# Two layers in one kernel: the first layer's instructions in another order, the second norm's groups by time step, whole 128-row blocks and h turned between gate and up in the last layer

## The chip, the cores and the metric

The program runs on one core of a Trainium2 chip. A core has five engines that each run their own stream of instructions and meet only at semaphores: TensorE (PE in the profile, with PEld for its weight loads), VectorE (DVE), ScalarE (ACT), GpSimd (POOL) and SyncE (SP, here only an issuer of DMAs). The metric is the device time of one execution in microseconds. TensorE runs at one of two clocks, 2.4 or 1.2 GHz; the profile gives the granted clock as a share of the full one.

## The reference

Four parts follow each other, each closed by a layer norm over the 256 channels of a row. There are 4 sequences of 1024 rows, all in float32.

```python
x = layernorm(x + selective_ssm(x))     # layer 0, attention's place
x = layernorm(x + moe(x))               # layer 0, 8 experts, top 2
x = layernorm(x + long_conv(x))         # layer 1, Krylov kernel, 1024 taps
x = layernorm(x + fp4_ffn(x))           # layer 1

def selective_ssm(x):                   # depthwise conv of 4 taps, then
    proj = conv(x) @ Win + b_in         # 16 delta, 2*16 B and 2*16 C columns
    delta, B_in, C = ...                # B and C: means over pairs
    A = -exp(A_log); dA = softplus(delta) * A; A_bar = exp(dA)
    B_bar = where(|A| < eps, taylor, (A_bar - 1) / A) * B_in
    h = scan(h = A_bar * h + B_bar)     # over the 1024 steps
    return (C * h) @ Wout + b_out

def moe(x):
    probs = softmax(x @ gate_w.T + gate_b)         # top 2 of 8
    return sum(probs[e] * (relu(x @ w1[e] + b1[e]) @ w2[e] + b2[e]) for e in top2)

def fp4_ffn(x):                         # q(): blocks of 16 to E2M1 and back
    gate, up = q(x) @ q(w_gate).T, q(x) @ q(w_up).T     # 704 columns each
    return q(silu(gate) * up) @ q(w_down).T
```

## The kernel before, in words

The rows are kept as 32 tiles of 128 rows in `X`; tile i = 8 b + j is step j of sequence b. Every engine's program is written out by hand, in the order in which it runs; a wait on a semaphore (`wait_ge`) holds all that stands behind it on that engine.

**First layer, state space part.** The work comes in eight units u = 4 h + b, half h of the sequence b. TensorE turns a unit's rows (`x_turned`), ScalarE copies them out (`x_cols_in`) and makes the first tap (`first_taps`), VectorE adds the other taps (`convolve(u)`, four or six instructions of 512 columns), TensorE projects (`project(u)`, and `tap_product` for units 2 to 5, whose second tap it takes over), ScalarE moves the delta, B and C rows out (`rows_in(u)`). Per half h there follow, in a chain between VectorE and ScalarE: `soft_arg(h)` (needs the delta rows of all four units), `soft_log(h)` (exp and log on ScalarE), `soft_plus(h)`, `a_bar(h)` (exp), `scan(h)`, which ends in `scanC_ready`. TensorE then multiplies by Wout (`out_rows(j)` for step j, first half of the steps after scan 0, second half after scan 1) and adds the router's part (`logits_scan`). VectorE's `ln1_in(j)` adds x, and takes mean and variance of the step's four tiles; GpSimd's `roots` gives 1/sqrt; ScalarE applies. `stay_busy(n, bank)` is n matmuls of the identity into an unused bank, each in two passes. In VectorE's order, small operations on the Krylov companion vector `a` (`ksum`, `kanorm`, `a_1`, `vw`) stand among the first convolutions; `convolve(2)`, five tiny operations on A, `convolve(3)`, `convolve(4)`, `soft_arg(0)` follow. After the last norm step, `r_p` (router logits times 1/sqrt, one operation for each sequence) opens a chain of VectorE operations that sorts rows to experts.

**First layer, experts.** 71 slot tiles, each with `up` (L1125) and `down` (L1135) on TensorE.

**Second norm.** SyncE loads the rows back in eight groups of four tiles (L453): group g = 2 b + h holds four steps that follow each other of one sequence. `ln2_in(g)` (VectorE), `roots` (GpSimd), `ln_apply` (ScalarE, L746) and `ln2_apply` (VectorE, L1679) work by these groups. TensorE waits for four groups, runs `stay_busy(22)` (L937), waits for all eight, and starts the long convolution with `enter(0)` (L1214), which reads steps 0 to 6 of all sequences; `direct` (L1235) reads all eight steps.

**Last layer.** A software pipeline over the 32 tiles, tile(i), in each engine. h has 704 columns, five blocks of 128 and one of 64 (`FT` = 6, `FLAST` = 64). TensorE's tile(i) is, in this order: `hq_cols(i-1)` (L1305, six transposes of quantized h), `gate_up(i+1)` (L1293, 16 matmuls of 352 columns, gate first), `qx_cols(i+2)` (L1280, two transposes), `down_q(i-1)` (L1331, 12 passes of 256 columns: ten with 128 rows of weights, the last two with 64). ScalarE's tile(i): `h_evac(i-1)` (L873, L875, L876: h's copies out of PSUM), `gate_silu(i+1)` (L867), `x_evac(i+2)` (L861), `in_apply`, `out_apply(i-2)` (L897). VectorE: `h_product(i)` (L1776, waits for silu and for up), then the quantization of h and x in seven interleaved steps, then sums and variances. GpSimd: roots (L587, L589) and the last two steps of the quantization (L601, L602).

## Time and profile before

| | us |
|---|---|
| median of 3 runs (1021.54 to 1022.87) | 1022.5 |
| the profiled execution | 1021.34 |
| its span, first to last instruction | 1019.5 |
| PE busy | 966.2 (95%) |
| DVE busy | 622.5 (61%) |
| ACT busy | 426.9 (42%) |
| POOL busy | 471.1 (46%) |

By stages, on the span's clock: the state space part to about 90, the sorting to 123, the experts' tiles to about 646, the second norm to 675, the long convolution to about 722, the last layer from there to the end. PE's busy share counts the `stay_busy` matmuls too. A share of busy time is a mean over stages that are bound in different ways, so each edit is read against the stage that it stands in: its timeline, the waits that end last in it, and the chain of work. In the timelines a line gives start, duration, engine, source line, operation, tiles and shapes, the number of instructions merged in it, and in brackets the idle time before it with what ended it; the duration of merged matmuls includes the drain of the last one, so that steps are read from starts, or from the chain, which leaves the drain out.

### The profile page before, as it was taken

How to read it: one execution, taken by the hardware profiler on the slowest of the kernel's cores; microseconds unless marked ns; L12 is line 12 of the kernel's file. 1: busy time of each engine (PE TensorE's matmuls, PEld its weight loads, DVE VectorE, ACT ScalarE, POOL GpSimd, SP SyncE). 2: the span in 40 equal slices, each digit the busy share in tenths (PEclk: the TensorE clock that was granted, in tenths of full speed). 3: DMA queues.
4: the chain of work that ended last, by engine and by line, in shares of the span. 5: the costliest groups of instructions: out<-in, count | busy, mean ns of one | idle time of the engine just before them, and what ended most of it. 6: DMA issues, size and time to landing. Idle time of an engine off the chain costs nothing.

```text
span 1019.5 us, 22176 instructions
## 1 busy us (share of the span) xinstructions
PE 966.2 (95%) x6246; PEld 809.8 (79%) x6247; DVE 622.5 (61%) x1811; ACT 426.9 (42%) x1144; POOL 471.1 (46%) x625
## 2 busy tenths in 40 slices
PE   7888899999999999999999999579999999999996
PEld 4446889999999999999999999379776666666664
DVE  6778734555555555554024545331798899999985
ACT  7754643434343434343444444353223333333332
POOL 1032044434343344434344443330278888888873
PEclk9999999999999999999999999889999999999999
DMA  5059856587878898986977754640000000000000
GB/s 176 13 187 360 249 163 207 159 240 193 221 235 263 212 276 240 307 246 195 268 238 206 221 174 137 165 100 3 1 1 17 15 15 15 15 15 15 15 15 26
DMA packets 126029, 148.38 MB, mean 146 GB/s; under 512 B 52560, under 2 KB 104604, under 8 KB 125344
## 3 DMA queue, kind: packets, MB, share of 16 engines
q1 hardware_dynamic: 111288, 128.67, 40.6%
q0 software_dynamic: 13680, 19.05, 9.4%
q8 instruction: 19, 0.31, 0.1%
q10 hardware_dynamic: 1016, 0.14, 0.1%
q14 instruction: 26, 0.21, 0.1%
HBM read 120.19 MB, written 31.84 MB: 149 GB/s over the span
## 4 chain that ended last, share of the span: by engine, by line
PE 86%; DVE 6%; ACT 3%; DMA 2%; issue 1%; POOL 1%; ACTq 0%; POOLq 0%; DVEq 0%; SPq 0%
PE bank L1125 25%; PE bank L1135 24%; PE bank L1293 14%; PE bank L1331 8%; PE bank L1305 2%; PE bank L1155 1%; PE bank L1235 1%; PE bank L1224 1%; PE bank L1013 1%; PE bank L937 1%; PE bank L1243 1%; PE bank L1000 1%; DMA x_rows<-X,scatter_ids 1%; PE bank L1214 1%; PE bank L1280 1%
## 5 line engine op out<-in xcount | busy, mean ns | idle before, releaser
L1125 PEld LDWEIGHTS bank<-X,W 128*128 128x128 f32 x2272 | 264.6, 192 | 5.6 <-issue 1.3
L1125 PE MATMUL bank<-X,W 128*128 128x128 f32 x2272 | 265.4, 275 | 1.2 <-ACT X L808 1.2
L1135 PE MATMUL bank<-W,X 128*128 x1136 | 257.0, 379 | 0.7 <-DVE X L1627 0.7
L1135 PEld LDWEIGHTS bank<-W,X 128*128 128x128 f32 x1136 | 210.3, 190 | 26.8 <-issue 1.1
L539 POOL DMA_INDIRECT x_rows<-X,scatter_ids x71 | 114.3, 1610 | 248.8 <-DMA x_rows<-X,scatter_ids 101.4
L800 ACT ACTIVATE X<-bank,b1T 128x128 f32<-128x128 f32 x568 | 161.8, 368 | 92.2 <-PE bank L1125 91.6
L1627 DVE TENSOR_TENSOR X<-bank,X 128x256 f32<-128x256 f32 x71 | 30.1, 424 | 257.3 <-PE bank L1135 254.5
L1293 PE MATMUL bank<-W 128*128 128x352 f32 x512 | 157.0, 460 | 0.9 <-ACT W L861 0.9
L1616 DVE SCALAR_TENSOR_TENSOR W<-kac,W 128x64 f32<-128x64 f32 x511 | 146.1, 286 | 16.5
L1293 PEld LDWEIGHTS bank<-W 128*128 128x128 f32 x512 | 94.8, 190 | 48.8 <-ACT W L861 1.4
L813 ACT ACTIVATE X<-X 128x256 f32<-128x256 f32 x71 | 36.1, 509 | 205.2 <-DVE X L1627 205.2
L528 POOL DMA_INDIRECT X<-x_rows,gather_ids x72 | 72.7, 1009 | 60.3 <-POOL gather_ids L525 58.3
L601 POOL TENSOR_TENSOR W<-W 128x256 f32<-128x256 f32 (+1 forms) x64 | 79.6, 1244 | 43.4 <-DVE W L1752 43.4
L1331 PE MATMUL bank<-W 128*128 128x256 f32 (+1 forms) x384 | 94.6, 388 | 0.5 <-ACT W L873 0.5
L1331 PEld LDWEIGHTS bank<-W 128*128 128x128 f32 (+1 forms) x384 | 67.8, 189 | 18.3 <-issue 10.6
L897 ACT ACTIVATE X<-X,W (+1 forms) x32 | 19.2, 601 | 125.2 <-POOL W L589 125.2
L587 POOL TENSOR_TENSOR W<-W,neghalf 128x1 f32<-128x1 f32 x64 | 42.4, 663 | 56.8 <-DVE W L1730 56.8
L525 POOL COPY gather_ids<-table_id 128x1 int32 (+1 forms) x72 | 52.6, 731 | 32.8 <-DVE table_id L1601 32.8
L602 POOL TENSOR_TENSOR W<-W 128x256 f32<-128x256 f32 (+1 forms) x64 | 64.2, 1003 | 5.0
L937 PE MATMUL bank<-ident 128*128 128x128 f32 x372 | 46.9, 289 | 17.2 <-ACT X L746 16.4
L937 PEld LDWEIGHTS bank<-ident 128*128 128x128 f32 x372 | 45.9, 205 | 19.4 <-issue 16.8
L499 POOL TENSOR_TENSOR rstd<-ve,neghalf 128x4 f32<-128x4 f32 x16 | 17.4, 1090 | 68.9 <-DVE ve L1508 57.9
(254 smaller groups left out, 1145.1 us busy)
## 6 DMA issues: line engine op xcount, KB each, us to landing
W<-in_L_ffn_w SPq DMA_DIRECT2D x79, 1024.0 KB, 12.0
x_rows<-X SPq DMA_DIRECT2D x16, 512.0 KB, 8.5
X<-in_L_attn_x SPq DMA_DIRECT2D x8, 512.0 KB, 8.9
t_rows<-k_rows SPq DMA_DIRECT2D x4, 1024.0 KB, 9.0
R<-t_rows SPq DMA_DIRECT2D x4, 1024.0 KB
X<-x_rows SPq DMA_DIRECT2D x8, 512.0 KB, 7.4
out<-X SPq DMA_DIRECT2D x32, 128.0 KB, 1.7
v_rows<-W SPq DMA_DIRECT2D x3, 1024.0 KB, 10.7
```

Of the source, the lines that this page charges most:

```text
L525: nc.gpsimd.tensor_copy(gather_ids[k][:, :], table_id[:, bass.ds(t, 1)]).then_inc(s("gather_copied"), 1)
L528: pool.indirect_dma_start(out=xg[k], out_offset=None, in_=x1_rows, in_offset=bass.IndirectOffsetOnAxis(ap=gather_ids[k][:, :].bitcast(U32) ...
L539: pool.indirect_dma_start(out=x2_rows, in_=y_out[k], in_offset=None, compute_op=ALU.add, out_offset=bass.IndirectOffsetOnAxis(ap=scatter_i ...
L601: link(nc.gpsimd.tensor_tensor(w_, w_, m_, ALU.subtract))
L602: return nc.gpsimd.tensor_tensor(blocks(dst), blocks(w_), scale.unsqueeze(2).broadcast_to([P, nb, FB]), ALU.mult)
L800: last = nc.scalar.activation(hT[k][:, q, :], bank(2 + 2 * k + hb)[:, P * (q % 4):P * (q % 4 + 1)], ACT.Relu, bias=b1T[:, bass.ds(e * HT + ...
L937: nc.tensor.matmul(to[:, 0:P], ident[:, :], ident[:, :], start=True, stop=True)
L1125: last = nc.tensor.matmul(bank(2 + 2 * k + hb)[:, P * q:P * q + P], w1_cur[k][:, kt, (4 * hb + q) * P:(4 * hb + q + 1) * P], xgT[k][:, kt, ...
L1135: last = nc.tensor.matmul(bank(6)[:, 0:D], hT[k][:, q, :], W2[:, bass.ds(e * (HT * D) + q * D, D)], start=(q == 0), stop=(q == HT - 1))
L1293: last = nc.tensor.matmul(psum[m][:, half, 0:FHALF], qxT[k][:, kt, :], wguT[m][:, kt, FHALF * half:FHALF * half + FHALF], start=(kt == 0), ...
L1331: last = nc.tensor.matmul(bank(4 + k)[:, 0:D], hqT[0:w, r, :], wdnT[0:w, r, :], start=(r == 0), stop=(r == FT - 1))
L1616: V.scalar_tensor_tensor(out=vw[:, then, 1:], in0=a_1, scalar=vw[:, now, KD:KD + 1], in1=vw[:, now, 0:KD], op0=ALU.mult, op1=ALU.add).then ...
```

## The change

It has four parts.

1. State space part: `project(2)` to `project(7)` stand earlier in TensorE's order, with 18 identity matmuls in place of 24 before `out_rows(0)` and 16 in place of 10 before `out_rows(4)`; ScalarE takes `rows_in`, `soft_log(0)` and `a_bar(0)` earlier; VectorE does `convolve(2)`, (3) and (4) at once, and the companion vector's five operations behind them.
2. `r_p` is made of steps 0 to 6 before the wait for the last root, and of step 7 behind it.
3. Second norm: group g is step g of the four sequences, in the load, the statistics, the roots and both appliers; `enter(0)` waits for seven groups, and the eighth is waited for behind it.
4. Last layer: h and the down weights are padded with zeros to six whole blocks (three memsets on GpSimd), ScalarE copies the last two blocks in one instruction, TensorE's order becomes gate, h turned, up, and ScalarE takes silu ahead of h's copies.

```diff
@@ SyncE
-                sp.dma_start(X[:, 4 * g:4 * g + 4, :], x2_tiles[:, 4 * g:4 * g + 4, :]).then_inc(s(f"x_in{g}"), 16)
+                sp.dma_start(X4[:, :, g, :], x2_steps[:, :, g, :]).then_inc(s(f"x_in{g}"), 16)
@@ GpSimd, behind the last scatter
+            nc.gpsimd.memset(wdnT[FLAST:P, FT - 1, :], 0.0).then_inc(s("pool_step"), 1)
+            pool.wait_ge(s("pool_step"), 4)
+            pool.wait_ge(s("wqT_ready"), 3 * KT)
+            for k in range(2):
+                nc.gpsimd.memset(hq_wide[k][:, FI:FT * P], 0.0).then_inc(s("pool_step"), 1)
+                pool.wait_ge(s("pool_step"), 5 + k)
-                roots(g, "ln2_var", "ln2_root", lambda v: v[:, 4 * g:4 * g + 4])
+                roots(g, "ln2_var", "ln2_root", lambda v: step_rows(v, g))
@@ ScalarE, first layer
             rows_in(1)
+            rows_in(2)
             x_cols_in(6)
             first_taps(6)
-            rows_in(2)
             rows_in(3)
+            soft_log(0)
             x_cols_in(7)
             first_taps(7)
-            soft_log(0)
+            a_bar(0)
+            rows_in(4)
             act.wait_ge(s("gate_parts"), 1)
...
-            rows_in(4)
-            a_bar(0)
+            rows_in(5)
             act.wait_ge(s("woG_done"), 1)
...
-            rows_in(5)
             rows_in(6)
@@ ScalarE, last layer
-                nc.scalar.copy(hqT[:, 4, :], bank(7)[:, 0:P])
-                nc.scalar.copy(hqT[0:FLAST, FT - 1, :], bank(7)[0:FLAST, P:2 * P]).then_inc(s("hqT_ready"), 1)
+                nc.scalar.copy(hqT[:, 4:FT, :].rearrange("p k n -> p (k n)"), bank(7)[:, 0:2 * P]).then_inc(s("hqT_ready"), 1)
...
+                if ahead > 0:
+                    gate_silu(i + 1)
                 if behind > 0:
                     h_evac(i - 1)
-                if ahead > 0:
-                    gate_silu(i + 1)
@@ TensorE, first layer
             x_turned(6)
+            project(2)
             tap_product(3, True)
+            project(3)
             logits_in(0)
-            project(2)
-            project(3)
             x_turned(7)
+            project(4)
+            project(5)
             parts_turned()
-            project(4)
             logits_in(1)
-            project(5)
             parts_product()
...
-            stay_busy(24, bank(1))
+            project(6)
+            stay_busy(18, bank(1))
...
             logits_scan(0)
-            project(6)
+            project(7)
             out_rows(1)
-            project(7)
...
-            stay_busy(10, out_bank(4))
+            stay_busy(16, out_bank(4))
@@ TensorE, second norm
-            pe.wait_ge(s("x2_ready"), NT // 4)
-            pe.wait_ge(s("x2_ready_too"), 5)
+            pe.wait_ge(s("x2_ready"), CARRY)
+            pe.wait_ge(s("x2_ready_too"), sum(n < B for n in LN2_ACT[:CARRY]))
             enter(0)
+            pe.wait_ge(s("x2_ready"), TB)
+            pe.wait_ge(s("x2_ready_too"), sum(n < B for n in LN2_ACT))
@@ TensorE, last layer
-                    w = P if r < FT - 1 else FLAST
-                    last = nc.tensor.transpose(psum[3].rearrange("p a n -> p (a n)")[0:w, P * r:P * r + P],
-                                               hq[k][:, P * r:P * r + w], ident[:, :])
+                    last = nc.tensor.transpose(psum[3].rearrange("p a n -> p (a n)")[:, P * r:P * r + P],
+                                               hq_wide[k][:, P * r:P * r + P], ident[:, :])
...
-                    w = P if r < FT - 1 else FLAST
-                    last = nc.tensor.matmul(bank(4 + k)[:, 0:D], hqT[0:w, r, :], wdnT[0:w, r, :],
+                    last = nc.tensor.matmul(bank(4 + k)[:, 0:D], hqT[:, r, :], wdnT[:, r, :],
...
             def tile(i, k, ahead=2, behind=True):
+                if ahead > 0:
+                    gate_or_up(i + 1, 1 - k, 0)
                 if behind and ahead < 0:
                     hq_cols_last(i - 1, 1 - k)
                 elif behind:
                     hq_cols(i - 1, 1 - k)
                 if ahead > 0:
-                    gate_up(i + 1, 1 - k)
+                    gate_or_up(i + 1, 1 - k, 1)
                 if ahead > 1:
                     qx_cols(i + 2, k)
@@ VectorE
             convolve(2)
+            convolve(3)
+            convolve(4)
             dve.wait_ge(s("a_exp"), 1)
...
-            convolve(3)
-            convolve(4)
+            link(V.reciprocal(ksum[:, 1:2], ksum[:, 0:1]))
+            V.tensor_scalar(kanorm, kar, ksum[:, 1:2], None, ALU.mult)
+            link(V.tensor_copy(a_1, kar))
+            link(V.copy_predicated(a_1, kmask.bitcast(I32).broadcast_to([P, KD]), kanorm))
+            V.tensor_copy(vw[0:NK, 0, 1:], kac[0:NK, 0, :])
...
-            dve.wait_ge(s("ln1_var_pow"), 2 * (TB - 1) + 1)
+            dve.wait_ge(s("ln1_var_pow"), 2 * (TB - 2) + 1)
...
+            dve.wait_ge(s("ln1_var_pow"), 2 * (TB - 1) + 1)
+            link(V.tensor_tensor(bje(r_p)[:, :, TB - 1], raw[:, :, TB - 1], step_rows(rstd, TB - 1).unsqueeze(2).broadcast_to([P, B, E]), ALU.mult))
```

`gate_or_up(i, k, m)` is `gate_up`'s body for m = 0 (gate) or m = 1 (up), with the waits of before. The five operations on the companion vector are taken out of their old places, among `convolve(1)`'s neighbours.

## Rows read from the trace of the kernel before

**Rows 1.** The page: the chain's shares of the span by engine.
```profile
PE 86%; DVE 6%; ACT 3%; DMA 2%; issue 1%; POOL 1%; ACTq 0%; POOLq 0%; DVEq 0%; SPq 0%
```

**Rows 2.** Timeline of VectorE, first layer (start, duration, engine, line, shapes, idle before).
```profile
33.09 0.69 DVE L1444 SCALAR_TENSOR_TENSOR W<-R 128x512 f32<-128x512 f32 x1 [2.40 <-ACT R L688]
...
39.60 0.69 DVE L1450 SCALAR_TENSOR_TENSOR W<-R,W 128x512 f32<-128x512 f32 x1 [3.05 <-ACT W L698]
...
50.39 4.30 DVE L1392 SCALAR_TENSOR_TENSOR W<-W,R 128x511 f32<-128x511 f32 x6
...
61.99 0.69 DVE L1444 SCALAR_TENSOR_TENSOR W<-R 128x512 f32<-128x512 f32 x1 [4.48 <-ACT R L688]
...
78.10 0.69 DVE L1496 TENSOR_TENSOR X<-X,bank 128x512 f32<-128x512 f32 x1 [1.22 <-PE bank L1048]
...
81.24 0.69 DVE L1496 TENSOR_TENSOR X<-X,bank 128x512 f32<-128x512 f32 x1 [0.51 <-PE bank L1048]
...
90.09 0.61 DVE L1532 TENSOR_TENSOR R<-bank,rstd 128x64 f32<-128x64 f32 x4 [1.16 <-POOL rstd L499]
```

**Rows 3.** Timeline of ScalarE, first layer.
```profile
30.27 4.19 ACT L688 ACTIVATE R<-bank,R 32x512 f32<-32x512 f32 x6 [0.82 <-PE bank L1013]
...
35.59 1.52 ACT L679 ACTIVATE W<-W,R 128x511 f32<-128x511 f32 x2
```

**Rows 4.** Timeline of TensorE, first layer.
```profile
28.28 3.67 PE L1013 MATMUL bank<-W,R 128*96 128x512 f32 x8
...
47.10 5.62 PE L937 MATMUL bank<-ident 128*128 128x128 f32 x48
...
59.37 1.88 PE L1013 MATMUL bank<-W,R 128*96 128x512 f32 x4
...
74.39 1.66 PE L1047 MATMUL bank<-V_first,R 64*128 64x512 f32 x4 [3.23 <-DVE R L1467]
```

**Rows 5.** Sums by windows: engines' busy time, then granted clock, DMA share, GB/s.
```profile
72.00:76.50 4.50, 2.10 (x5) 0.80 (x6) 4.39 (x11) 3.11 (x7) 2.50 (x9) 0.82 1.10 348
```

**Rows 6.** Timelines of TensorE and ScalarE at the second norm.
```profile
667.78 7.26 PE L937 MATMUL bank<-ident 128*128 128x128 f32 x44 [16.42 <-ACT X L746]
...
673.92 1.09 ACT L746 ACTIVATE X<-X,minus,rstd 128x256 f32<-128x256 f32 x2 [0.44 <-POOL minus L503]
```

**Rows 7.** Chain of work in the last layer (start, duration, what, count).
```profile
820.28 2.79 PE bank L1331 x12
823.07 0.81 PE bank L1305 x6
823.87 4.74 PE bank L1293 x16
828.61 0.22 PE bank L1280 x2
```

**Rows 8.** Chain of work among the experts' tiles.
```profile
152.00 3.46 PE bank L1135 x16
```

**Rows 9.** Timeline of the weight loads, last layer.
```profile
822.37 0.29 PEld L1331 LDWEIGHTS bank<-W 64*128 64x128 f32 x2 [0.33 <-issue]
823.00 0.61 PEld L1305 LDWEIGHTS bank<-ident,W 128*128 128x128 f32 x6 [0.33 <-issue]
```

**Rows 10.** Timeline of the weight loads while the quantized weights are turned.
```profile
646.93 0.73 PEld L1179 LDWEIGHTS bank<-ident,W 64*128 64x128 f32 x6 [0.17 <-issue]
647.83 0.73 PEld L1179 LDWEIGHTS bank<-ident,W 64*128 64x128 f32 x6 [0.17 <-issue]
...
649.83 1.26 PEld L1187 LDWEIGHTS bank<-ident,W 128*128 128x128 f32 x12
```

**Rows 11.** Timeline of the last layer: first tile's start, VectorE's and ScalarE's slack.
```profile
746.08 0.87 PE L1305 MATMUL bank<-ident,W 128*128 128x128 f32 x6 [0.81 <-POOL W L602]
...
826.66 0.76 ACT L867 ACTIVATE W<-bank 128x704 f32<-128x704 f32 x1
...
828.83 0.89 DVE L1776 TENSOR_TENSOR W<-W,bank 128x704 f32<-128x704 f32 x1 [0.77 <-PE bank L1293]
```

More of the change, by code:

```diff
@@ L245, in build @@
         silu = carve(W1, at, FI)
-        hq = [carve(W1, at, FI) for _ in range(2)]
+        hq_wide = [carve(W1, at, FT * P) for _ in range(2)]
+        hq = [v[:, 0:FI] for v in hq_wide]
         hqT = carve(W1, at, FT, P)
@@ L1348, in _ @@
             pe.wait_ge(s("wqT_ready"), n)
+            pe.wait_ge(s("pool_step"), 6)
             pe.wait_ge(s("conv_read"), 4 * BATCHES + 1)
             qx_cols(0, 0)
-            gate_up(0, 0)
+            for m in range(2):
+                gate_or_up(0, 0, m)
             qx_cols(1, 1)
@@ L1673, in ln2_in @@
                 dve.wait_ge(s(f"x_in{g}"), 32)
-                ln_var(range(4 * g, 4 * g + 4), lambda v: v[:, 4 * g:4 * g + 4], "ln2_var")
+                ln_var(range(g, NT, TB), lambda v: step_rows(v, g), "ln2_var")
             def ln2_apply(g):
                 dve.wait_ge(s("ln2_root"), g + 1)
-                for i in range(4 * g + LN2_ACT[g], 4 * g + 4):
+                for i in range(g + TB * LN2_ACT[g], NT, TB):
                     last = V.tensor_scalar(X[:, i, :], X[:, i, :], mv[:, i, 0:1], rstd[:, i:i + 1], ALU.subtract, ALU.mult)
```

43 lines of the change are left out of this document (17 added, 26 removed).

## The prediction

> **What bounds the kernel now.** I read the chain of work first: TensorE holds 86% of it [rows 1]. Its stages differ, though, so each edit is read at its own place. In the state space part the timelines of VectorE, ScalarE and TensorE are laid side by side: TensorE is busy much of the time with identity matmuls, and what ends late is a chain through VectorE, which stands still three times, 2.40 + 3.05 + 4.48 = 9.93 us, each time for ScalarE [rows 2]. Behind it, the last norm steps wait for TensorE, whose clock had fallen [rows 2, 4, 5]. The experts' tiles are TensorE back to back and the change doesn't touch them. In the last layer TensorE is the bound without a gap of its own making: one tile of the chain is 2.79 + 0.81 + 4.74 + 0.22 = 8.56 us [rows 7], which with rounding is the step from 820.28 to 828.83, 8.55 [rows 7, 11], so only what makes TensorE's own instructions shorter helps there.
>
> **State space part.** ScalarE today makes `soft_log(0)` behind `first_taps(7)`, which begins at 35.59 and ends at 37.0 [rows 3]; VectorE gets it at 39.60 [rows 2], so exp, table load and log last 2.5 us. The new order, worked forward from the starts (each time is an estimate from them):
> - `convolve(2)` to `(4)` have twelve instructions of 0.70 us (six in 4.30, less the overlap) [rows 2] and stand 1.0 us earlier, as the companion's operations went behind them; all end at about 29.0. The sum of VectorE's work up to `soft_arg(0)` is unchanged, and it waits there anyway, so the moved operations cost nothing.
> - `project(2)` no longer stands behind `tap_product(3)` and `logits_in(0)`, some 1.8 us each: it ends at 26.5; `project(3)` ends at 30.1 where the pair ended at 31.8 [rows 4]. ScalarE: `rows_in(2)` 26.8 to 28.9, `x_cols_in(6)` and `first_taps(6)` to 31.5, `rows_in(3)` (three of 0.70) [rows 3] from there. Its first row is there at 32.2, so `soft_arg(0)` starts at 32.2 instead of 33.09. `soft_log(0)` follows at 33.6 and ends at 36.2 instead of 39.6.
> - VectorE: from `soft_plus(0)` at 39.60 to `convolve(7)`'s end at 54.7 it works without a stall, 15.1 us [rows 2]. The same from 36.3 on ends at 51.4, with `convolve(6)` done at 42.9 and `scan(0)` at 47.1: 3.3 us earlier.
> - TensorE: all of projects 4 and 5, the transposes and `logits_in(1)` run on from 32.9 to 42.4; `parts_product` and `project(6)` to 45.4; 18 identity matmuls at 5.62/24 = 0.234 us [rows 4] to 49.6. So here they, and no more the scan (47.1), set `out_rows(0)`; it is still 3 us before today's 52.7. `out_rows(0)` and `logits_scan(0)` (2.9, by estimate) to 52.5, `project(7)` (1.88, less the drain) to 54.3: today it ends at 61.2 [rows 4]. Its delta row is there at 55.1, and `soft_arg(1)` starts then, not at 61.99. `out_rows(1)` ends at 56.3 and becomes what is late next: `ln1_in(1)` starts at 56.4 instead of 62.6. **This is 6.2 us**, and from there VectorE's order and work are those of before to the end of scan 1: today 11.8 us, 62.6 to 74.39 [rows 2, 4], so at 68.1. `soft_log(1)` and `a_bar(1)` end at 58.4 and 61.8, before they are wanted.
> - TensorE then waits for scan 1. Today it idles 3.23 us, the clock in that stretch is 0.82, and VectorE waits 1.22 us for `out_rows(4)` and 0.51 for the next one [rows 2, 4, 5]. With 16 identity matmuls instead of 10 the idle time is 68.1 - 66.5 = 1.6 us, half of today's. I take the full clock for this and **1.7 us** for both waits; the other end is 0, if the clock falls again.
> - `r_p`: today VectorE waits 1.16 us for the last root and then makes four operations in 0.61 us [rows 2]. Seven eighths of it now fill the wait (4 x 0.15 = 0.6 < 1.16), and one of about 0.16 us stays: **0.45 us**.
> The W2 loads wait for `project(7)` and so start 6.9 us earlier, and x1's stores queue behind them; sorting and first gathers move with them. Sum of this part 6.2 + 1.7 + 0.45 = 8.35 us; between 6.5 and 9.
>
> **Second norm.** `enter(0)` needs steps 0 to 6 and could go about 1.5 us before the last group's appliers end at 675.0. But TensorE starts `stay_busy(22)` at the fourth group, 667.78, and that takes 7.26 us, to 675.04 [rows 6]. This cover is unchanged, and it ends when the last group does. So **0**; the gate that was removed is replaced by one that stood beside it. As the clock's rise falls inside these 44 passes, they may be shorter or longer by about 1.5 us, and I keep that for the range. GpSimd's three memsets and their waits come while it waits for the rows' loads, and nothing is queued behind them but roots whose statistics come later: 0. Loads by steps have the same 1 KB rows: 0.
>
> **Last layer, whole blocks.** TensorE's weight loads run ahead of the matmuls, except at two places in a tile: before the 64-row load and before the first 128-row load that follows it, each with 0.33 us of idle time [rows 9]. The same appears where the quantized weights are turned: six transposes with one of 64 rows step by 0.90 us, while twelve that have 128 rows, two of them with only 64 columns, take 1.26 us [rows 10]. So rows, not columns, break the run-ahead, and a wait doesn't: the fifth down block waits on a semaphore and shows no break. Priced: `down_q`'s 12 passes take 2.79 us; among the experts 16 passes of the same 256 columns with 128 rows take 3.46, so 12 take 2.60 [rows 7, 8]: 0.19 saved. `hq_cols`'s six transposes take 0.81; two of `qx_cols` take 0.22, so six take 0.66 [rows 7]: 0.15 saved. Together 0.34 us a tile. 29 such tiles lie before the last up product (their ends are 8.55 us apart throughout), 29 x 0.345 = **10.0 us**. A padded block streams no more columns than before, so it costs nothing more.
>
> The Trainium skill (page "TensorE: Matmul & The Clock Gate", section "Step-by-step: what each phase is for") says that a weight load is pulled ahead of running matmuls only if the row groups don't conflict or the background buffer takes it, and also that a load's time goes by its columns and that "row count K doesn't matter here". By the first the break is the change of row groups, as I price it. By the second alone a 64-row block would cost what a 128-row one does and whole blocks would give nothing. The trace shows the step lengthened with the row count, which speaks for the first.
>
> **Last layer, order.** At the first turned tile TensorE waits 0.81 us for GpSimd [rows 11]; gate(2), whose x is long there, now fills that: **0.9 us** with what follows. After it gate, h, up in any order are the same work. H's transposes come 2.4 us later in the tile, so their data, which is in time today, has more room. ScalarE: silu (0.76) goes ahead of the copies, the merged copy gives back 0.16; today all of them are done by 827.4 [rows 11] and `down_q` starts at 828.83. Silu first puts the copies' end there too, 1.4 us ahead; the loop reaches over two tiles, each shorter by 0.34, so some 0.7 us are left. VectorE has 0.77 us of waiting a tile [rows 11]; 0.43 are left. At the tail VectorE's chain behind the last up product sets the end; the last `down_q` gives **0.2 us**. Sum of the layer 10.0 + 0.9 + 0.2 = 11.1 us.
>
> **Sum.** Span 1019.5 - 8.35 - 11.1 = 1000.05. The profiled execution is 1.84 us over its span, and the median 1.2 us above that execution; I take the gain off the median: 1022.5 - 19.45 = 1003.0 us.
>
> **The rivals.**
> 1. *A part of the gain in the last layer is taken by another engine.* VectorE's round leaves 0.43 us, ScalarE's copies 0.7. For it: both are estimates, and GpSimd and VectorE lengthen each other's instructions as they overlap anew. Against it: both margins are positive. If half of the 0.345 is lost: 5 us, 1008.
> 2. *The breaks are not from the 64 rows*, the second price above: the layer gives only 1.1 us, 1013. Against it: rows 9 and 10 show it at three kinds of places.
> 3. *The clock falls before `out_rows(4)`* or the front's steps are each some tenths later: 1.7 to 2 us, 1005.
> 4. *Slower than before: silu ahead of h's copies.* `down_q` waits each tile for ScalarE, which waits for GpSimd's root of two tiles earlier, which waits for VectorE, which waits for TensorE. It decides once the copies come more than 0.7 us later than worked out; each 0.1 beyond costs 3 us, and 19.5/30 = 0.65 us beyond makes the kernel slower, that is 1.35 us in all. With 1.0 beyond: 1003 + 30 = 1033.
> 5. *The change doesn't do what it says at the second norm*, which is my forecast.
>
> **How the numbers follow.** Forecast 0.60, rival 1 0.14, rival 2 0.06, rival 3 0.17, rival 4 0.03. The range: low end, the front's best and a shorter `stay_busy(22)`, 1003 - 0.6 - 1.5 - 0.9 for what I rounded: 1000. High end, rival 1 with half of the block gain lost and the clock fallen: 1003 + 5 + 1.7 = 1009.7, 1010. Left out are rival 2, most of rival 4 and the worse part of rival 1. A measurement of this kernel can tell about 0.2%, 2 us. Faster: all but rival 4 and a corner of rival 1 in which nothing remains, 0.95; same 0.02; slower 0.03.
>
> **What would show it.** In the chain of the last layer: 12 passes of `down_q` at 2.6 us, six transposes at 0.66, a tile at 8.2 us, no 0.33 us before weight loads; if rival 1 holds, a wait on ScalarE or VectorE takes their place. In VectorE's timeline: `soft_arg(1)` at about 55 and no wait above 1.5 us before it but those at 32 and 36; the last norm step ends at 81 instead of 88.9 (82.7 with the clock fallen). At the second norm: `enter(0)` right behind the identity matmuls. I am wrong if the tile stays above 8.4 us, or if the first gather moves by less than 6.5 us.

## The result, and the profile after

The changed kernel takes 1012.99 us (median, 1011.22 to 1024.73) against 1022.59 us of the kernel before, a ratio of 0.9912 with a 95% interval of 0.9894 to 0.9930. That is faster, clear of the noise but by less than 1%: 9.6 us between the medians, where 19.5 were forecast, and the time lies outside the range of 1000 to 1010. The profiled execution's span is 1009.4 us, 10.1 less than the 1019.5 of before.

The front did what it was worked out to do. VectorE's timeline of the changed kernel, first layer (start, duration, engine, line, shapes, count, idle before), which answers to [rows 2]:
```profile
32.30 0.69 DVE L1444 SCALAR_TENSOR_TENSOR W<-R 128x512 f32<-128x512 f32 x1 [1.43 <-ACT R L694]
...
36.30 0.69 DVE L1450 SCALAR_TENSOR_TENSOR W<-R,W 128x512 f32<-128x512 f32 x1 [0.54 <-ACT W L704]
...
55.04 0.69 DVE L1444 SCALAR_TENSOR_TENSOR W<-R 128x512 f32<-128x512 f32 x1 [0.65 <-ACT R L694]
56.45 0.69 DVE L1501 TENSOR_TENSOR X<-X,bank 128x512 f32<-128x512 f32 x1 [0.71 <-PE bank L1052]
...
73.23 0.69 DVE L1501 TENSOR_TENSOR X<-X,bank 128x512 f32<-128x512 f32 x1 [0.17 <-PE bank L1052]
...
82.08 0.19 DVE L1540 TENSOR_TENSOR R<-bank,rstd 128x32 f32<-128x32 f32 x1 [0.25 <-POOL rstd L499]
```
`soft_arg(0)` starts at 32.30 (32.2 forecast), `soft_arg(1)` at 55.04 (55.1), `ln1_in(1)` at 56.45 (56.4). The three long waits of [rows 2], 9.93 us, are down to 1.43 + 0.54 + 0.65 = 2.62; one of 0.71 for TensorE has come in ahead of `ln1_in(1)`, as forecast. TensorE's row in front of the last norm steps and the sums of the stretch behind it, which answer to [rows 4, 5]:
```profile
68.03 1.13 PE L1051 MATMUL bank<-V_first,R 64*128 64x512 f32 x4 [1.59 <-DVE R L1467]
```
```profile
70.00:76.50 6.50, 6.50 (x20) 1.89 (x19) 6.16 (x27) 4.26 (x9) 3.52 (x7) 1.00 1.10 348
```
It waits 1.59 us instead of 3.23, the granted clock is 1.00, the upper of its two levels, all through the stretch, instead of 0.82, and VectorE's waits for `out_rows` fall from 1.73 us to 0.17.

In the last layer the blocks of 128 rows do shorten TensorE's own instructions, but it no longer works without a gap. TensorE's timeline of the changed kernel in the loop (columns as above):
```profile
810.09 2.76 PE L1333 MATMUL bank<-W 128*128 128x256 f32 x12
...
818.29 2.76 PE L1333 MATMUL bank<-W 128*128 128x256 f32 x12
...
826.92 0.44 PE L1286 MATMUL bank<-ident,W 128*128 128x128 f32 x2 [0.48 <-ACT W L881]
827.19 2.75 PE L1333 MATMUL bank<-W 128*128 128x256 f32 x12
...
835.39 2.76 PE L1333 MATMUL bank<-W 128*128 128x256 f32 x12
```
From one `down_q` to the next it is 8.20, 8.90 and 8.20 us, and so on by turns: every second tile has the step that was forecast, the other gives it back, and two tiles take 17.10 us, exactly as before. The gap stands ahead of `qx_cols`, which waits for ScalarE's copy of h (L881); by starts the tile is 0.70 us longer, of which the bracket shows 0.48, as it counts from the end of the drain. From the first `down_q` (741.49; 751.74 before) to the end both kernels take 267.9 and 267.8 us, so in its steady part the last layer gained nothing. The page's chain shows where it went; where TensorE had 86% [rows 1], it now has
```profile
PE 61%; POOL 14%; issue 9%; DVE 6%; ACT 6%; DMA 1%; POOLq 1%; ACTq 0%; DVEq 0%; SPq 0%
```
and the new 13 points of GpSimd ("POOL") all lie in the last layer. So do most of the 8 new points of "issue": between 800 and 830 us every piece of the chain is one of GpSimd's or stands between two of them.

Against the same places before, `stay_busy(22)` of the second norm starts 8.42 us earlier, `enter(0)` behind it 9.22, the first `down_q` 10.25, and the end comes 10.1 earlier. So the front gave 8.4 us, the second norm 0.8, the first turned tile 1.0, and the 29 tiles behind it nothing.

### The profile page after: what moved, and what is told of

It reads as the page before. It is cut to its first block, busy times and chain, and to the rows that moved or that the text cites. A ratio compares the mean times of both kernels' runs of the same rounds, so it can differ in the third digit from the quotient of the medians.

```text
span 1009.4 us, 22169 instructions
## 1 busy us (share of the span) xinstructions
PE 952.8 (94%) x6246; PEld 811.3 (80%) x6247; DVE 629.9 (62%) x1812; ACT 425.7 (42%) x1112; POOL 484.8 (48%) x628
## 4 chain that ended last, share of the span: by engine, by line
PE 61%; POOL 14%; issue 9%; DVE 6%; ACT 6%; DMA 1%; POOLq 1%; ACTq 0%; DVEq 0%; SPq 0%
PE bank L1129 25%; PE bank L1139 24%; POOL W L607 6%; POOL W L593 4%; PE bank L1298 2%; POOL W L595 2%; PE bank L1159 2%; PE bank L1239 1%; PE bank L1228 1%; PE bank L941 1%; POOL W L608 1%; ACT R L694 1%; ACT W L685 1%; PE bank L1247 1%; DMA x_rows<-X,scatter_ids 1%
## 5 line engine op out<-in xcount | busy, mean ns | idle before, releaser
L1298 PE MATMUL bank<-W 128*128 128x352 f32 x512 | 161.9, 460 | 0.9 <-ACT W L867 0.9
L1298 PEld LDWEIGHTS bank<-W 128*128 128x128 f32 x512 | 94.7, 190 | 44.0 <-ACT W L867 1.4
L607 POOL TENSOR_TENSOR W<-W 128x256 f32<-128x256 f32 (+1 forms) x64 | 78.5, 1226 | 30.3 <-DVE W L1759 30.3
L1333 PE MATMUL bank<-W 128*128 128x256 f32 x384 | 88.4, 380 | 0.5 <-ACT W L879 0.5
L593 POOL TENSOR_TENSOR W<-W,neghalf 128x1 f32<-128x1 f32 x64 | 52.3, 818 | 55.8 <-DVE W L1737 55.8
L1333 PEld LDWEIGHTS bank<-W 128*128 128x128 f32 x384 | 70.5, 190 | 9.2 <-ACT W L879 0.7
L525 POOL COPY gather_ids<-table_id 128x1 int32 (+1 forms) x72 | 52.4, 727 | 32.2 <-DVE table_id L1608 32.2
L608 POOL TENSOR_TENSOR W<-W 128x256 f32<-128x256 f32 (+1 forms) x64 | 64.9, 1014 | 5.0
L941 PE MATMUL bank<-ident 128*128 128x128 f32 x372 | 44.7, 281 | 17.1 <-ACT X L752 16.4
L595 POOL TENSOR_SCALAR W<-W 128x1 f32<-128x1 f32 x64 | 43.0, 672 | 13.2 <-POOL W L593 12.9
```

The lines of the kernel that those rows point to most:

```text
L593: link(nc.gpsimd.tensor_tensor(rs_[k], ve_[k], neghalf[:, 0:1], ALU.pow))
L607: link(nc.gpsimd.tensor_tensor(w_, w_, m_, ALU.subtract))
L608: return nc.gpsimd.tensor_tensor(blocks(dst), blocks(w_), scale.unsqueeze(2).broadcast_to([P, nb, FB]), ALU.mult)
L941: nc.tensor.matmul(to[:, 0:P], ident[:, :], ident[:, :], start=True, stop=True)
L1298: last = nc.tensor.matmul(psum[m][:, half, 0:FHALF], qxT[k][:, kt, :], wguT[m][:, kt, FHALF * half:FHALF * half + FHALF], start=(kt == 0), ...
L1333: last = nc.tensor.matmul(bank(4 + k)[:, 0:D], hqT[:, r, :], wdnT[:, r, :], start=(r == 0), stop=(r == FT - 1))
```

## The experiments

Four theories are named in the expectations. **R**: the 64-row blocks cost nothing, the gain was never there. **S**: ScalarE's new order (silu ahead of h's copies) makes ScalarE late. **G**: GpSimd's round of the tile, its instructions lengthened by VectorE's beside them, is longer than TensorE's 8.20. Later **L** (it matters which instructions of the two meet) against **F** (only the amount of their work matters). "Step" is the time between two starts of `down_q`. Each ratio is to the kernel before, measured in the same set of runs; medians of different rows come from different sets, so small differences between rows are better read from the ratios.

| kernel | median us | ratio to before, 95% | step us |
|---|---|---|---|
| changed kernel | 1012.99 | 0.9912 [0.9894, 0.9930] | 8.20 / 8.90 |
| e4_old_last_layer | 1015.02 | 0.9907 [0.9870, 0.9943] | 8.55 |
| e3_order_64rows | 1013.81 | 0.9896 [0.9860, 0.9932] | 8.59 |
| e1_blocks_old_order | 1012.21 | 0.9879 [0.9843, 0.9914] | 2 of 8.20, then 8.51 |
| e2_act_order_old | 1011.87 | 0.9875 [0.9839, 0.9911] | 8.51 |
| e6_out_late | 1009.24 | 0.9874 [0.9847, 0.9901] | 7 of 8.20, then 8.51 |
| e7_bias_on_scalar | 1011.82 | 0.9895 [0.9869, 0.9921] | 8.21 / 8.74 |
| e8_bias_copies_first | 1007.47 | 0.9850 [0.9824, 0.9875] | 3 of 8.20, then 8.36 |
| e9_gpsimd_one_more | 1019.23 | 0.9963 [0.9948, 0.9977] | 8.75 |
| e10_root_next_tile | 1008.96 | 0.9870 [0.9853, 0.9888] | 7 of 8.20, then 8.51 |
| e11_root_next_copies_first | 1009.68 | 0.9876 [0.9859, 0.9894] | 7 of 8.20, then 8.51 |
| e12_root_next_bias | 1007.08 | 0.9850 [0.9832, 0.9867] | 11 of 8.20, then 8.36 |
| e13_late_bias_copies | 1006.90 | 0.9853 [0.9835, 0.9871] | 11 of 8.20, then 8.36 |
| e14_roots_between_bias | 1098.62 | 1.0768 [1.0704, 1.0832] | 11.6 on the mean |
| e15_roots_between | 1112.36 | 1.0886 [1.0856, 1.0916] | 12.2 on the mean |
| e16_roots_between_only | 1113.38 | 1.0889 [1.0862, 1.0916] | 12.2 on the mean |
| e17_root_before_x | 1014.54 | 0.9934 [0.9910, 0.9958] | 5 of 8.20, then 8.73 |
| e18_root_before_x_bias | 1013.53 | 0.9914 [0.9885, 0.9943] | 5 of 8.20, then 8.60 |

### The parts of the change, one by one

All four keep the new front. e4 takes the whole last layer back to what it was, e1 only both orders, e2 only ScalarE's, e3 only the blocks:
```diff
 # e1, e4: TensorE, tile()
-    gate_or_up(i + 1, 1 - k, 0)
     hq_cols(i - 1, 1 - k)
+    gate_or_up(i + 1, 1 - k, 0)
     gate_or_up(i + 1, 1 - k, 1)
 # e1, e2, e4: ScalarE, tile()
-    gate_silu(i + 1)
     h_evac(i - 1)
+    gate_silu(i + 1)
 # e3, e4: down_q; hq_cols, hq_cols_last likewise, and two copies in h_evac again
-    matmul(bank(4 + k)[:, 0:D], hqT[:, r, :], wdnT[:, r, :], ...)
+    w = P if r < FT - 1 else FLAST
+    matmul(bank(4 + k)[:, 0:D], hqT[0:w, r, :], wdnT[0:w, r, :], ...)
```


> The changed kernel with the last layer's tile as before on TensorE and ScalarE: h turned ahead of gate and up, h's copies ahead of silu, last block of 64 rows (only GpSimd's three memsets stay). Every theory: the front keeps its 8.3 us, and the last layer's step is the 8.55 us of before, so about 1014.3. If the layer's part of the change brings something, this kernel is 1.5 to 2 us slower than the changed one.

> Whole blocks alone: the changed kernel with both orders of before, TensorE's and ScalarE's. Theory S (silu ahead of h's copies makes ScalarE late for qx_cols, and that eats the gain): the step is TensorE's own 8.20 us, about 1004. Theory G (GpSimd's round, lengthened by VectorE beside it, is the floor whatever the order): step 8.5 us or more, 1012 to 1014. Theory R (the breaks don't come from 64 rows): the chain shows 2.79 and 0.81 us again, 1014.

> The changed kernel with only ScalarE's order undone: h's copies ahead of silu, TensorE's order stays gate, h, up. Theory S: copies done 0.75 us earlier in a tile, no wait of TensorE before qx_cols, step 8.2 to 8.3, 1004 to 1007. Theory G: step 8.5 or more, 1012 to 1014, with a wait on silu or on GpSimd in the place of the wait on the copies.

> The two new orders alone: the last block is 64 rows again on TensorE and in ScalarE's copies. TensorE's own work is 8.55 us a tile. Theory S: the orders cost nothing while TensorE is this slow, step 8.55, 1013 to 1014.5. Theory G with contention that follows the order: the step may come out above 8.55, 1015 or more.

e4 is 8.5 us faster than the 1023.49 us of before on the same chip: **nearly the whole gain of the change is the front's**. Beyond it, the last layer's edits bring 2 us by the medians and nothing by the ratios (0.9912 against 0.9907), both within the intervals. R falls: with whole blocks (e1) the first two steps are 8.20, and no weight load of the loop has an idle 0.33 us, put down to "issue", ahead of it any more. e3's step of 8.59 speaks neither for G nor for S: no wait of TensorE for another engine is printed in its loop. Behind the 64-row block there now stand the gate's passes instead of h's transposes, and they take 2.63 us instead of 2.53. With the blocks alone, in either order, the step then settles at 8.51. Busy times in the same 153 us of the loop (columns: PE, PEld, DVE, ACT, POOL busy with counts, granted clock, DMA share, GB/s), first the kernel before, then the changed kernel, then e1:
```profile
811.00:964.00 153.00, 153.00 (x646) 106.27 (x645) 140.65 (x395) 52.08 (x126) 127.40 (x144) 1.00 0.04 15
```
```profile
811.00:964.00 153.00, 148.71 (x646) 108.31 (x645) 144.27 (x395) 50.85 (x107) 134.73 (x145) 1.00 0.05 15
```
```profile
811.00:964.00 153.00, 151.34 (x649) 108.16 (x648) 143.10 (x397) 51.65 (x108) 142.79 (x145) 1.00 0.05 15
```
GpSimd has the same number of instructions, 144 or 145, and works 127, 135 and 143 us on them. Its groups say which. The same groups of GpSimd in the kernel before and in e1 (mean ns of one, then idle time before and what ended it):
```profile
L601 POOL TENSOR_TENSOR W<-W 128x704 f32<-128x704 f32 x18 | 32.3, 1792 | 16.1 <-DVE W L1752 16.1
...
L587 POOL TENSOR_TENSOR W<-W,neghalf 128x1 f32<-128x1 f32 x36 | 24.1, 668 | 0.0
```
```profile
L593 POOL TENSOR_TENSOR W<-W,neghalf 128x1 f32<-128x1 f32 x36 | 37.7, 1046 | 0.0
L607 POOL TENSOR_TENSOR W<-W 128x704 f32<-128x704 f32 x19 | 31.9, 1679 | 0.0
L595 POOL TENSOR_SCALAR W<-W 128x1 f32<-128x1 f32 x36 | 28.3, 787 | 7.4 <-POOL W L593 7.4
L608 POOL TENSOR_TENSOR W<-W 128x704 f32<-128x704 f32 x18 | 24.9, 1386 | 1.4
```
Before, GpSimd stands 16.1/18 = 0.90 us a tile waiting for VectorE. In e1 that wait is gone, and the power of a single column (L587, now L593) takes 1046 ns in place of 668: twice a tile, 0.76 us. The product behind it (L589, now L595) takes 787 in place of 677, 0.22 us a tile more, and L607 0.11 less: 0.87 in all, about the wait that was there. The time that looked free has been filled by longer instructions, not by more of them. And GpSimd waits for nobody: 142.79 us of work, 7.4 in which its product waits for its own power, and 1.4 ahead of L608 in each of its two sizes make the whole 153.0. TensorE's weight loads for h's transposes wait for it in every tile of e1:
```profile
822.03 0.64 PEld L1309 LDWEIGHTS bank<-ident,W 128*128 128x128 f32 x6 [0.50 <-POOL W L608]
```

S holds for a small part: e2 differs from the changed kernel only in ScalarE's order and has a steady 8.51 instead of 8.55, 29 x 0.04 = 1.2 us by the steps, 1.1 by the medians, 3.8 by the ratios, whose intervals overlap.

### The ring through ScalarE

In the changed kernel ScalarE's first row ahead of each late copy shows it standing behind GpSimd's last step of the tile:
```profile
824.87 0.60 ACT L901 ACTIVATE X<-X,W  x1 [5.51 <-POOL W L595]
825.38 0.74 ACT L873 ACTIVATE W<-bank 128x704 f32<-128x704 f32 x1
826.01 0.58 ACT L879 COPY W<-bank 128x512 f32<-128x512 f32 x1
826.48 0.39 ACT L881 COPY W<-bank 128x256 f32<-128x256 f32 x1
```
The last of them ends at 826.87, and `qx_cols` starts at 826.92. e6 puts that application behind the copies of the next tile:
```diff
 def tile(i, k, ahead=4, behind=3):      # ScalarE
     if ahead > 0: gate_silu(i + 1)
     if behind > 0: h_evac(i - 1)
+    if behind > 2: out_apply(i - 3, 1 - k)
     if ahead > 1: x_evac(i + 2, k)
     if ahead > 3: in_apply(i + 4, k)
-    if behind > 1: out_apply(i - 2, k)
 # VectorE, out_var(i): waits for the root of i - 2, whose buffer it reuses
+    dve.wait_ge(s("ln4_root"), i - 1)
```


> The changed kernel with ScalarE's last step of the tile, the application of the last norm to tile i - 2, moved behind h's copies of the next tile, so that ScalarE doesn't stand waiting for GpSimd's L595 (5.5 us a tile) with other work queued behind it. S and any loop through that wait: the step falls to 8.2 to 8.4 us, 1004 to 1010 us. G: nothing of GpSimd's work changes, 8.50 to 8.55 us a tile, 1012 to 1014 us.

Neither theory alone has it (the time, 1009.24 us, lies in the first range, the settled step in the second). For seven tiles the step is 8.20, so the ring was real; then it settles at 8.51, not above it and not below, which is G's floor. GpSimd is behind by 0.31 us each tile, and once its lead is used up (7 x 0.31 = 2.2 us, by this sum), TensorE waits for it. The settled state, GpSimd's timeline in e6:
```profile
864.30 0.75 POOL L607 TENSOR_TENSOR W<-W 128x256 f32<-128x256 f32 x1
865.13 0.62 POOL L608 TENSOR_TENSOR W<-W 128x256 f32<-128x256 f32 x1
865.71 1.20 POOL L593 TENSOR_TENSOR W<-W,neghalf 128x1 f32<-128x1 f32 x1
```
and VectorE's in the same stretch:
```profile
863.61 0.86 DVE L1748 TENSOR_SCALAR W<-W 128x44 f32<-128x44 f32 x2
...
865.16 1.33 DVE L1752 SCALAR_TENSOR_TENSOR W<-W 128x704 f32<-128x704 f32 x1
```
L608 starts 0.03 us before L1752. L1752 takes 1.33 us where it took 0.87 in the kernel before (L1745 there), 0.46 more, and the power, L593, which starts while L1752 runs, ends 0.42 us after it. No wait is printed for either; the blocked time is inside "busy". So a busy share doesn't tell which engine is the bound: in the same 153 us VectorE is busy for 152.42 in e6 and for 143.10 in e1, with the same instructions and the same step. In e6 its L1748 (44 columns) takes 861 ns, in e1 237, and e1 prints a wait for TensorE instead.

This agrees with the Trainium skill (page "SBUF — State Buffer", section "Who interferes with whom"): an instruction of VectorE with two inputs in SBUF, or in a two-port mode, and one of GpSimd that reads SBUF use the same pair of ports, and the one that comes second stands still until the first is done. L1752 has two such inputs and is lengthened; L1783, with one input in SBUF and one in PSUM, takes 0.87 to 0.89 us in every kernel here. L1748, which has one input, is lengthened too; whether it runs in a two-port mode no run here shows.

### Less and more work on GpSimd

e7 and e8 move the small product L595 of both norms to ScalarE (e8 with ScalarE's old order), e9 adds one unused product to GpSimd:
```diff
 # GpSimd, root()
-    link(tensor_tensor(rs_[k], ve_[k], neghalf[:, 0:1], ALU.pow))
-    tensor_scalar(nb_[k], rs_[k], mv_[k][:, 0:1], -1.0, ALU.mult, ALU.mult).then_inc(s(done), 1)
+    tensor_tensor(rs_[k], ve_[k], neghalf[:, 0:1], ALU.pow).then_inc(s(done), 1)
 # VectorE, in_var(i): the mean's buffer is free only when ScalarE has applied it
-    dve.wait_ge(s("ln3_root"), i - 1)
+    dve.wait_ge(s("ln3_applied"), i - 1)
 # ScalarE, ahead of in_apply and out_apply
+    activation(nm, mean, ACT.Identity, scale=-1.0)
+    activation(nb, nm, ACT.Identity, scale=rs)
 # e9 instead, in root3()
     root(i, k, "ln3_var", "ln3_applied", ve3, mv3, rs3, nb3, "ln3_root")
+    tensor_scalar(spare, spare_in, spare_in, -1.0, ALU.mult, ALU.mult)
```


> The changed kernel, with one small instruction of each norm of the last layer moved from GpSimd to ScalarE: -mean/deviation is worked out by two instructions of ScalarE (-mean, then times 1/deviation) in place of GpSimd's L595, which takes 0.74 us, twice a tile. Nothing else changes, TensorE's and ScalarE's order among it. Theory G (GpSimd's round, lengthened by VectorE, holds the tile at 8.50 to 8.55 us instead of TensorE's 8.20): GpSimd's round falls by about 1.5 us, to 6.5, so TensorE's or VectorE's own sum sets the step: 8.20 to 8.30 us, over 30 tiles 7 to 10 us less, 1003 to 1006 us. Theory S (the short waits of ScalarE's order, the silu ahead of h's copies, hold the tile): ScalarE gets four instructions more in each tile, nothing is gained: 1013 us or up to 5 us more. A third, V (VectorE's own round is the bound, whichever engine makes the bias): the step stays at 8.4 to 8.5, 1010 to 1012 us.

> As e7_bias_on_scalar, and ScalarE's order is that of the kernel before (h's copies ahead of the next tile's silu). G: as e7_bias_on_scalar, 8.20 to 8.30 us a tile, 1003 to 1006 us, and no difference between the two beyond 1 us. S: this one alone reaches 8.20 to 8.30, e7_bias_on_scalar stays near 8.5. If the silu ahead of the copies is of use, as the change supposes, this one is slower than e7_bias_on_scalar by 0.1 to 0.4 us a tile, 3 to 12 us.

> The changed kernel with one more instruction on GpSimd in each tile of the last layer (a product of one column like L595, 0.74 us, whose result nobody uses). G: GpSimd's round of the tile grows by its whole length, 0.6 to 0.9 us a tile, over 30 tiles 18 to 27 us: 1031 to 1040 us. S: GpSimd has slack, which takes most of it in: below 0.2 us a tile, 1013 to 1019 us.

e9's added instruction, and the first of the groups beside it:
```profile
L594 POOL TENSOR_TENSOR W<-W,neghalf 128x1 f32<-128x1 f32 x34 | 35.6, 1047 | 0.0
...
L600 POOL TENSOR_SCALAR W<-neghalf 128x1 f32<-128x1 f32 x18 | 4.7, 263 | 0.0
```
My figure was wrong: the product takes 263 ns, and the 740 I had taken for it is what the same product takes where it meets VectorE. So the result, 1019.23 us, lies in neither range of the expectation. The step grows from GpSimd's 8.51 to 8.75, 0.24 (0.20 from the changed kernel's mean of 8.55), nearly the instruction's whole length, and GpSimd again waits for nobody: it has no room that could take in a quarter of a microsecond. That makes its round the floor. The time grows by 6.2 us by the medians, 5.2 by the ratios, 7.1 by the spans.

With L595 gone (e8) the step falls to 8.36, and GpSimd waits 1.8 us a tile for VectorE; e7, with silu first, stays at 8.48 on the mean (S's part is 0.11 us a tile here, 4.4 us between the medians). Both miss G's 8.20 to 8.30, and the two differ by more than its 1 us; e7 is where V had put it. e13 puts e8 and e6 together, e12 the same with silu first:

> e8_bias_copies_first (8.36 us a tile, 1007.5 us) with ScalarE's last application moved behind h's copies of the next tile, as in e6_out_late; the power stays where it meets L1752. What holds e8_bias_copies_first at 8.36 is ScalarE coming late (VectorE waits 0.3 us for L909 in every second tile, TensorE 0.5 us for L881 in each): if that is ScalarE standing at GpSimd's root, the step falls to 8.20 to 8.25, 1003 to 1004 us. If it is the meeting of the power and L1767, nothing changes: 8.36.

ScalarE standing at the root isn't what holds e8: the fall to 8.20 doesn't come. In e13's sums VectorE, the third busy column, has no pause left:
```profile
811.00:964.00 153.00, 153.00 (x661) 110.64 (x659) 152.23 (x400) 67.94 (x180) 117.57 (x110) 1.00 0.05 15
```
and its L1767 (before: L1745, 872 ns) is still long:
```profile
L1767 DVE SCALAR_TENSOR_TENSOR W<-W 128x704 f32<-128x704 f32 x18 | 23.9, 1330 | 0.0
```
It looks like VectorE's own lengthened round. But e8 has the same step with 6.0 us of idle time on VectorE in these 153 us, 0.33 a tile. What the two have in common is where L1763 ends. e8:
```profile
859.77 1.80 POOL L607 TENSOR_TENSOR W<-W 128x704 f32<-128x704 f32 x1 [1.81 <-DVE W L1774]
861.50 0.89 DVE L1760 TENSOR_REDUCE W<-W 128x44 f32<-128x704 f32 x1 [0.34 <-ACT X L909]
861.65 1.39 POOL L608 TENSOR_TENSOR W<-W 128x704 f32<-128x704 f32 x1
862.72 0.43 DVE L1763 TENSOR_SCALAR W<-W 128x44 f32<-128x44 f32 x2
868.12 1.80 POOL L607 TENSOR_TENSOR W<-W 128x704 f32<-128x704 f32 x1 [1.81 <-DVE W L1774]
```
and e13:
```profile
860.54 1.80 POOL L607 TENSOR_TENSOR W<-W 128x704 f32<-128x704 f32 x1 [1.81 <-DVE W L1774]
862.42 1.39 POOL L608 TENSOR_TENSOR W<-W 128x704 f32<-128x704 f32 x1
863.22 0.71 DVE L1763 TENSOR_SCALAR W<-W 128x44 f32<-128x44 f32 x2
```
In both, L1763 ends 0.11 to 0.12 us behind GpSimd's L608, whether VectorE stood idle before it (e8) or not (e13); this pair takes 0.24 us where it meets nothing (L1748 in e16). So the 8.36 are a ring of both engines. L607 waits for VectorE's L1774, and from its start to the end of L608 it is 3.27 us; L1763 gets through only then, and VectorE's work from there to the end of L1774 takes until L607 starts again, 5.08 to 5.09. Their sum is 8.35 to 8.36, and what VectorE has to spare inside the 3.27 us is shown as idle in e8 and as busy in e13. e18 below fits: 3.27 + 5.34 = 8.61. This is read from the traces; no run here changes the ring alone. So behind GpSimd's 8.51 stands this ring's 8.36, and both are above TensorE's 8.20. At 1006.90 us e13 is nevertheless 6 us faster than the changed kernel and the fastest of all, with e12 and e8 beside it.

### Where they meet

```diff
 # GpSimd, tile(): e10, e11, e12 (on top of e6; e11 and e12 as their expectations say)
+    root4(i - 3, 1 - k)
     root3(i + 4, k)
     round_h(i, k)
     round_x(i + 3, 1 - k)
-    root4(i - 2, k)
```


> As e6_out_late, and on GpSimd the root of the last norm (L593, the power, and L595) is no longer the tile's last step: it stands at the start of the next tile, for the tile before. No work is added or left out. Theory L (GpSimd's round is 8.51 us because two instructions meet: the power L593, 0.55 us by itself, takes 1.20 when it starts while VectorE's L1752 runs, and L1752 takes 1.33 in place of 0.87): GpSimd's round falls by some 0.45 us, below TensorE's 8.20, VectorE's by as much. Step 8.20 to 8.30 us, in place of 8.51, 1003 to 1005 us from after's 1013. Theory F (GpSimd has so many instructions beside a dense VectorE that they meet somewhere else, and the round is what it was): 8.45 to 8.55 us, 1009 to 1013 us.

> As e10_root_next_tile with ScalarE's order of the kernel before (h's copies ahead of the next tile's silu). If the step of e10_root_next_tile is TensorE's 8.20, the two are within 1 us of each other. If the silu ahead of the copies costs where GpSimd isn't the bound, as e7_bias_on_scalar (8.48 us a tile) against e8_bias_copies_first (8.36) says, this one is 0.05 to 0.12 us a tile faster, 1.5 to 4 us.

> As e10_root_next_tile, with the bias of both norms on ScalarE as in e7_bias_on_scalar. Least work on GpSimd of all. L: 8.20 us a tile, as e10_root_next_tile, 1002 to 1005 us. F: this one alone comes below 8.4.

e10 and e11 tell nothing of L, since I had overlooked that in a loop without a pause "last of the tile" and "first of the next tile" are the same place: within 3 ns they have e6's mean durations. They do say that ScalarE's order is worth nothing once GpSimd is the bound (1008.96 and 1009.68). e12 has e13's time and step, so with L595 gone ScalarE's order is worth nothing either, as long as the last application stands late. The next three change GpSimd's order in earnest, by putting both roots between the rounding of h and that of x (e16 on the changed kernel, e15 on e6, e14 on e13):
```diff
 # GpSimd, tile()
-    root3(i + 4, k)
     round_h(i, k)
+    root4(i - 2, k)
+    root3(i + 4, k)
     round_x(i + 3, 1 - k)
-    root4(i - 2, k)
```

> The changed kernel (8.20 and 8.90 us in turn) with the new order on GpSimd and nothing else. The root of the last norm now comes some 2 us earlier in the tile, so ScalarE, which waited up to 5.5 us for it, comes on time. L: 8.20 to 8.35 us a tile, 1003 to 1008 us. F: 8.5 to 8.6 us, 1011 to 1014 us.

> e6_out_late (8.51 us a tile) with the same new order on GpSimd, the bias still GpSimd's. L: the power and L1752 take 0.2 to 0.5 us less each, 8.20 to 8.35 us a tile, 1003 to 1006 us. F: 8.45 to 8.6 us, 1008 to 1012 us.

> As e13_late_bias_copies (8.36 us a tile, VectorE busy 99.5% of the time), with GpSimd's order in the tile changed: rounding of h, root of the last norm, root of the first norm, rounding of x, in place of first norm's root, h, x, last norm's root. Same work on every engine. Theory L (it is where they meet): L1752's twin L1767, now 1.33 us, starts beside a power of 0.55 us and no longer right behind L608's start, so it falls to 0.9 to 1.15, VectorE's round by 0.2 to 0.4 us, below 8.20: TensorE's step, 8.20 to 8.25 us, 1003 to 1004 us. Theory F (the amount of work): the meeting moves to another pair, 8.3 to 8.45 us, 1006 to 1009 us.

All three are far slower than either theory had put them, 1113.38, 1112.36 and 1098.62 us, some 12 us a tile. It is a ring that I had made: the root of the first norm now waits for the rounding of h, which waits for the end of VectorE's round; ScalarE's application waits for the root; VectorE's next round waits for the application. The groups of e16, GpSimd, then VectorE (same columns):
```profile
L593 POOL TENSOR_TENSOR W<-W,neghalf 128x1 f32<-128x1 f32 x24 | 13.2, 549 | 0.0
...
L595 POOL TENSOR_SCALAR W<-W 128x1 f32<-128x1 f32 x24 | 6.3, 264 | 4.9 <-POOL W L593 4.9
```
```profile
L1745 DVE TENSOR_REDUCE W<-W 128x44 f32<-128x704 f32 x13 | 11.5, 886 | 62.8 <-issue 33.6 <-ACT X L896 29.2
...
L1752 DVE SCALAR_TENSOR_TENSOR W<-W 128x704 f32<-128x704 f32 x13 | 11.4, 879 | 0.0
```
The failure has a use. Where the two engines take turns, the power takes 549 ns, the product 264 and L1752 879. In e1 the first two take 1046 and 787, in e6 L1752 takes 1.33 us. Two powers and two products are 2 x (0.50 + 0.52) = 2.0 us a tile which GpSimd has only from meeting VectorE; by this sum, an estimate, its round would be near 6.5 us without them.

The last two leave the first root in its place and move only the last norm's root ahead of the rounding of x:
```diff
 # GpSimd, tile()
+    root4(i - 2, k)
     round_x(i + 3, 1 - k)
-    root4(i - 2, k)
```


> e6_out_late (8.51 us a tile), on GpSimd the root of the last norm stands between the rounding of h and that of x, in place of behind x's. Same work. L (it is where they meet): with the power (0.55 us when it meets nothing) out of the place behind L1752, the round shortens by 0.2 to 0.5 us: 8.20 to 8.35 us a tile, 1003 to 1005 us. F (the amount of work both have): another pair meets, 8.45 to 8.6 us, 1008 to 1011 us.

> e13_late_bias_copies (8.36 us a tile, set by VectorE, which never pauses; L1767 takes 1.33 us) with the same move. L: L1767 falls to 0.9 to 1.1 us, 8.20 to 8.25 us a tile, 1003 to 1004 us. F: L1767 or another of VectorE's instructions stays as long, 8.3 to 8.4 us, 1006 to 1008 us.

Both are slower than with the old order, 8.73 against 8.51 and 8.60 against 8.36, with the very same work. In e17 the last norm's power is back at its undisturbed length, but the rounding of x behind it is not:
```profile
857.12 0.57 POOL L593 TENSOR_TENSOR W<-W,neghalf 128x1 f32<-128x1 f32 x1
857.89 0.26 POOL L595 TENSOR_SCALAR W<-W 128x1 f32<-128x1 f32 x1 [0.21 <-POOL W L593]
858.12 1.36 POOL L607 TENSOR_TENSOR W<-W 128x256 f32<-128x256 f32 x1
```
and on VectorE L1752 is down to 0.91, while its twin for x, 0.41 in e6, is up to 0.95 (mean 946 ns; the columns are those of the timelines):
```profile
857.98 0.91 DVE L1752 SCALAR_TENSOR_TENSOR W<-W 128x704 f32<-128x704 f32 x1
858.82 0.95 DVE L1752 SCALAR_TENSOR_TENSOR W<-X,W 128x256 f32<-128x256 f32 x1
```
In e18 L1767 falls from 1.33 us only to 1.15, its twin for x rises from 0.41 to 0.84. F, as "only the amount counts", falls: the same work gives 8.51 or 8.73 by what meets what. L is right in that, and wrong in its forecast that leaving one meeting shortens the round: a dearer one came in its place. Whether any order gets below 8.36 wasn't tried.

## Why the prediction was wrong, point by point

- **What bounds the kernel**: right for before. The step that failed is the sentence that only what shortens TensorE's own instructions helps in the last layer, and with it the term of 10.0 us, which takes it that TensorE stays the bound at 8.20 us a tile. That is true down to the next engine's round, and that one I had not measured: no row of GpSimd's timeline of the loop stands among the rows, though GpSimd's wait there (0.90 us a tile) and its length are the term that decides.
- **State space part**: right, start by start. 8.35 us forecast; the chain's common operation (L1541) starts at 82.31 in the changed kernel and at 90.75 before, 8.44 less, and the first gather at 116.23 instead of 124.63. e4, which keeps only this and the second norm of the change, is 8.5 us faster by the medians, 8.1 by the spans. The clock term (1.7) held, at 1.56 by the waits for `out_rows`.
- **Second norm**: 0 forecast. The identity matmuls ahead of `enter(0)` take 6.55 us in the changed kernel and 7.37 in e4, which has the same code there:
```profile
659.36 6.55 PE L941 MATMUL bank<-ident 128*128 128x128 f32 x44 [16.36 <-ACT X L752]
```
```profile
659.62 7.37 PE L943 MATMUL bank<-ident 128*128 128x128 f32 x44 [16.10 <-ACT X L752]
```
  7.26 before [rows 6] lies between: by the mean clocks of windows of 1 us it goes from 0.50 to 1.00 about 4.4 us after their start before, 2.9 in the changed kernel and 4.7 in e4, as allowed for. The 0.7 us that the changed kernel's profiled execution has less here is that, and no gain of the new groups can be told.
- **Last layer, whole blocks**: the price of 0.345 us a tile was right (8.20 instead of 8.55), though not its shares: by starts `down_q`'s twelve passes and what follows them give 0.29 and h's transposes 0.06, not 0.19 and 0.15. What was wrong is that it would arrive. 10.0 us forecast, -0.1 measured. With the work and the order of the changed kernel GpSimd, lengthened by VectorE, needs 8.51 us for a tile, and the ring through ScalarE adds 0.04. e1's first two tiles have the whole 0.35, and e3, with 64-row blocks in the new order, has its idle 0.33 us ahead of the weight loads again. The Trainium skill's sentence that a load's rows don't matter (section cited in the prediction) is about the load's own time, and there the trace agrees: before, a 64-row load takes 184 ns and a 128-row load of `down_q` 190. What the 64 rows cost lies in when the load is pulled ahead, not in its length.
- **Last layer, order**: the 0.9 us at the first turned tile came, as 1.0 (`hq_cols` without a wait behind the first gate). ScalarE's 0.7 us of slack was reckoned to `down_q`. The wait that ended last was another, that of `qx_cols` for h's copy, by which bank 7 comes free; it was in the code and I left it out.
- **Rival 1** is what happened: named with its mechanism (GpSimd and VectorE lengthen each other), priced at half the block's gain, when all of it went, and given 0.14. With all of it lost its own sum would have been 1003 + 10 = 1013, which is the time measured; that it fits so closely is in part luck, as the second norm's 0.7 us stood in no sum. **Rival 4**'s ring exists, at 0.04 us a tile (e2) to 0.11 (e7 against e8), not 1.0. **Rival 2** is refuted by e1, **rival 3** by the clock.
- **The range**: its high end took half of rival 1's loss for no stated reason. Had it taken the case that the next engine keeps the old step, it would have taken the whole 10.0 us.

## What to carry to other kernels

Before an instruction of the bounding engine is shortened, write down the round of every other engine in that loop, its waits taken off, and treat the difference as slack only if its instructions can't grow: on GpSimd and VectorE they grow as the slack goes, and the profile books that as busy time. For the same reason a busy share near 100% doesn't make an engine the bound (VectorE in e6 and e13); two runs with the same step and different shares show the slack. A ring is found by asking, for each wait in the loop, what ended last in the changed order, bank reuse among it, and not only for the instruction that was late before. For a bound the whole gain of a step, not half of it, belongs to the rival in which another engine keeps the old pace.
